# The layer norm's constant as a 33rd column of the squares, in the last stage of a convolution, attention and experts kernel

### What does this kernel compute?

```python
def _ln_t(v, eps=1e-05):
    m = jnp.mean(v, axis=-1, keepdims=True)
    s = jnp.var(v, axis=-1, keepdims=True)
    return (v - m) / jnp.sqrt(s + eps)
...
    x = x + _L0_conv_ref(_gn(x), ...)
    t = _to_tokens(x)
    t = t + _L1_attn_ref(_ln_t(t), ...)
    t = t + _L1_ffn_ref(_ln_t(t), router_w, router_b, expert_w, expert_b)
    x = _from_tokens(t, x)
```

### What was edited?

The tile SQ gets 33 columns instead of 32 per token. GpSimd writes C x LN_EPS into the 33rd once, early in `attend`; ScalarE writes the squares into the first 32. The sum over 33 columns is then C times the variance plus the constant, so the TENSOR_SCALAR that scaled it and added the constant is left out. The square root takes its input with a scale of 1/C, and the Newton step carries 1/C in its constant. The same is done for image 0 in `attend` and for the other 15 in `finish`.

```diff
-def newton_rsqrt(link, eng, r, v, t):
+def newton_rsqrt(link, eng, r, v, t, scale=1.0):
     link(eng.tensor_tensor(t, r, r, ALU.mult))
-    link(eng.scalar_tensor_tensor(out=t, in0=t, scalar=-0.5, in1=v, op0=ALU.mult, op1=ALU.mult))
+    link(eng.scalar_tensor_tensor(out=t, in0=t, scalar=-0.5 * scale, in1=v, op0=ALU.mult, op1=ALU.mult))
...
-                 sb("T1", [P, 4, NC, C]), sb("XH", [P, NC, C]), sb("SQ", [P, NC, C]), sb("Z16", [P, NC, G, C], F16),
+                 sb("T1", [P, 4, NC, C]), sb("XH", [P, NC, C]), sb("SQ", [P, NC, C + 1]), sb("Z16", [P, NC, G, C], F16),
...
             def finish_weights_zero():
                 for t in (fin.wv, fin.wv0, fin.wz, fin.wz0):
                     nc.gpsimd.memset(t[:], 0.0)
+                nc.gpsimd.memset(fin.SQ[:, :, C:C + 1], C * LN_EPS)
...
                 if 0 < n < N:
                     act.wait_ge(t1_cen, n + 1)
-                    nc.scalar.activation(SQ[:], XH[:], ACT.Square).then_inc(t1_sq, 1)
+                    nc.scalar.activation(SQ[:, :, 0:C], XH[:], ACT.Square).then_inc(t1_sq, 1)
                     act.wait_ge(t1_var, n + 1)
-                    nc.scalar.activation(lrs[:], lvar[:], ACT.Sqrt).then_inc(t1_std, 1)
+                    nc.scalar.activation(lrs[:], lvar[:], ACT.Sqrt, scale=1.0 / C).then_inc(t1_std, 1)
...
                     dve.wait_ge(t1_sq, n + 1)
-                    link(nc.vector.tensor_reduce(lvar[:], SQ[:], AX.X, ALU.add))
-                    nc.vector.tensor_scalar(lvar[:], lvar[:], 1.0 / C, LN_EPS, ALU.mult, ALU.add).then_inc(t1_var, 1)
+                    nc.vector.tensor_reduce(lvar[:], SQ[:], AX.X, ALU.add).then_inc(t1_var, 1)
                     dve.wait_ge(t1_std, n + 1)
                     link(nc.vector.reciprocal(lrs[:], lrs[:]))
-                    newton_rsqrt(link, nc.vector, lrs[:], lvar[:], ltmp[:])
+                    newton_rsqrt(link, nc.vector, lrs[:], lvar[:], ltmp[:], 1.0 / C)
```

More of the change, by code:

```diff
@@ L1320, in _ @@
                         act.wait_ge(fin.t1_cen, 1)
-                        nc.scalar.activation(fin.SQ[:], fin.XH[:], ACT.Square).then_inc(fin.t1_sq, 1)
+                        nc.scalar.activation(fin.SQ[:, :, 0:C], fin.XH[:], ACT.Square).then_inc(fin.t1_sq, 1)
             act.wait_ge(fin.t1_var, 1)
-            nc.scalar.activation(fin.lrs[:], fin.lvar[:], ACT.Sqrt).then_inc(fin.t1_std, 1)
+            nc.scalar.activation(fin.lrs[:], fin.lvar[:], ACT.Sqrt, scale=1.0 / C).then_inc(fin.t1_std, 1)
             keep(N - 1, NT - 1)
@@ L1442, in first_tokens @@
                 dve.wait_ge(fin.t1_sq, 1)
-                link(nc.vector.tensor_reduce(fin.lvar[:], fin.SQ[:], AX.X, ALU.add))
-                nc.vector.tensor_scalar(fin.lvar[:], fin.lvar[:], 1.0 / C, LN_EPS, ALU.mult, ALU.add).then_inc(fin.t1_var, 1)
+                nc.vector.tensor_reduce(fin.lvar[:], fin.SQ[:], AX.X, ALU.add).then_inc(fin.t1_var, 1)
                 dve.wait_ge(fin.t1_std, 1)
                 link(nc.vector.reciprocal(fin.lrs[:], fin.lrs[:]))
-                newton_rsqrt(link, nc.vector, fin.lrs[:], fin.lvar[:], fin.ltmp[:])
+                newton_rsqrt(link, nc.vector, fin.lrs[:], fin.lvar[:], fin.ltmp[:], 1.0 / C)
                 link(nc.vector.tensor_tensor(fin.XH[:], fin.XH[:], per_token(fin.lrs[:]), ALU.mult))
```

### What does the profiler show before the change?

One profiled execution on the slowest core, in us unless ns is written; L12 is line 12 of the kernel. 1 busy time (PEld: TensorE's weight loads), 2 busy tenths in 40 slices (PEclk: granted clock), 3 DMA queues, 4 the chain that ended last, 5 costly groups with the idle time before them and its releaser, 6 DMA issues. The chain is left out here.

```text
span 2668.6 us, 46972 instructions
## 1 busy us (share of the span) xinstructions
PE 2402.8 (90%) x18454; PEld 974.8 (37%) x18454; DVE 2313.6 (87%) x4140; ACT 1593.7 (60%) x2090; POOL 407.9 (15%) x456
## 2 busy tenths in 40 slices
PE   3889888379999999999999999999999998898887
PEld 1344343112222222222222222222222223787875
DVE  5486875699999999999999999999999993899997
ACT  1153343337777777777777777777777777243333
POOL 0021121300000001000000000000000000566666
PEclk9999999579999999999999999999999999677777
DMA  7797793510202212202012022021020001233230
GB/s 170 172 272 206 211 272 101 168 43 1 61 1 61 61 68 61 54 9 61 19 43 62 1 61 61 1 61 39 24 61 1 25 25 52 70 110 104 80 110 25
DMA packets 68110, 206.29 MB, mean 77 GB/s; under 512 B 20630, under 2 KB 33554, under 8 KB 61234
## 3 DMA queue, kind: packets, MB, share of 16 engines
q1 hardware_dynamic: 64034, 185.27, 25.2%
q0 software_dynamic: 3040, 15.57, 1.6%
q10 hardware_dynamic: 816, 2.46, 0.3%
HBM read 80.14 MB, written 61.31 MB: 53 GB/s over the span
## 5 line engine op out<-in xcount | busy, mean ns | idle before, releaser
L1395 DVE TENSOR_REDUCE at_XM<-at_psX 128x1 f32<-128x448 f32 x2688 | 1546.1, 619 | 88.7 <-PE at_psX L1220 68.0
L1301 ACT ACTIVATE at_PR<-at_psS 128x896 f32<-128x896 f32 x1344 | 1163.4, 915 | 455.8 <-PE at_psS L1196 453.9
L1238 PE MATMUL at_psV<-at_PR,at_V 128*32 128x448 f32 x5376 | 645.2, 552 | 0.1
L1196 PE MATMUL at_psS<-at_US,at_KS 128*128 128x448 f16 x2688 | 636.3, 356 | 1.0 <-ACT at_PR L1301 0.7
L1220 PE MATMUL at_psX<-at_KS,at_US 64*128 64x448 f16 x1344 | 489.7, 364 | 65.2 <-DVE at_XM L1395 43.0
L1220 PE MATMUL at_psX<-at_KS,at_UH 64*128 64x448 f16 x1344 | 489.7, 364 | 0.0
L1220 PEld LDWEIGHTS at_psX<-at_KS,at_US 64*128 64x128 f16 x1344 | 124.6, 93 | 719.7 <-DVE at_XM L1395 660.2
L1196 PEld LDWEIGHTS at_psS<-at_US,at_KS 128*128 128x128 f16 x2688 | 201.6, 98 | 272.0 <-ACT at_PR L1301 114.1
L1358 POOL CAST at_mrow<-at_mt 7x128 f16<-7x128 f32 x64 | 17.9, 279 | 1609.9 <-DVE at_mt L1414 1257.0
L1713 POOL TENSOR_TENSOR fi_WE<-fi_WE 128x256 f32<-128x256 f32 (+1 forms) x224 | 214.4, 983 | 99.6 <-DVE fi_WE L1767 99.4
L414 PE MATMUL psA<-sb_stacks,sb_lhs 128*32 128x448 f32 x1568 | 158.4, 550 | 6.2 <-DVE sb_X L882 6.2
(11 more groups left out here) (217 smaller groups left out, 1997.0 us busy)
## 6 DMA issues: line engine op xcount, KB each, us to landing
sums<-at_O SPq DMA_DIRECT2D x16, 1568.0 KB, 6.3
fi_SUMS<-sums SPq DMA_DIRECT2D x16, 1568.0 KB, 6.8
sb_stacks<-sb_T SPq DMA_DIRECT2D x64, 270.5 KB, 6.9
sb_stacks<-sb_Xp SPq DMA_DIRECT2D x64, 248.8 KB, 6.9
sb_stacks<-sb_Xp SPq DMA_DIRECT2D x64, 248.0 KB, 6.0
sb_stacks<-sb_T SPq DMA_DIRECT2D x64, 172.5 KB, 7.8
at_KS<-key_stacks SPq DMA_DIRECT2D x32, 208.0 KB, 6.8
fi_RES<-residual SPq DMA_DIRECT2D x16, 400.0 KB, 7.3
```

The lines of the kernel that those rows point to most:

```text
L1196: last = nc.tensor.matmul(psS[:, at % 2, k, 0:TILE], KS[:, b, (2 * c + k) * P:(2 * c + k + 1) * P], US[:, b, t * TILE:(t + 1) * TILE], sta ...
L1238: last = nc.tensor.matmul(psV[C * q:C * q + C, 0:TILE], V[:, b, G * k + q, :], PR[:, (n * 2 * STEPS + 2 * q4 + q // 2) % PRS, q % 2, :], s ...
L1301: nc.scalar.activation(PR[:, f % PRS], psS[:, at % 2, :, 0:TILE], ACT.Exp).then_inc(p_ready, 1)
L1395: nc.vector.tensor_reduce(o, psX[:, (at + j) % 3, 0:TILE], AX.X, ALU.max).then_inc(x_done, 1)
```

### What were the times without the change?

| what | value |
|---|---|
| time, median of 3 runs | 2670.52 us (2670.18 to 2671.5) |
| the profiled execution's own time | 2670.73 us |
| its span in the trace | 2668.6 us |
| busy over the span: TensorE, VectorE | 2402.8 us (90%), 2313.6 us (87%) |
| busy over the span: ScalarE, GpSimd | 1593.7 us (60%), 407.9 us (15%) |
| granted TensorE clock over the span | 0.93 |

### What did the forecast say?

In the last stage VectorE's norm or TensorE's matmuls bound each image; the norm only where TensorE waits for Z16. 7 x 0.45 + 3 x 0.22 = 3.8 us, kept as 3.5 us, gave 2667.0 us, range 2664.4 to 2670.2 us.

### Did it help?

Run time stayed within half a per cent, down by 0.33%.

| | before | changed |
|---|---|---|
| time, median (lowest to highest), same chip | 2671.5 us (2670.07 to 2673.12) | 2662.15 us (2658.87 to 2666.97) |
| ratio to before, 95% interval | | 0.9967 [0.9957, 0.9976] |
| span of the profiled execution | 2668.6 us | 2663.2 us |

The change makes the kernel faster by 0.33%, about 8.8 us by the ratio (6.4 to 11.5 us by its interval; the medians are 9.35 us apart).

The account below looks back on a forecast made before the run.

Parts of the forecast that it names:

- the operation stood on the path: Last stage, VectorE's layer norm: removing the 0.54 us TENSOR_SCALAR lets the square root follow its table load, gaining 0.45 us per norm.
- the 33rd column hides under the table load: Sum of squares: the extra column lengthens it by about 0.03 us, most of which hides under the square root's table load.
- the norm of image 0 gains nothing: Attention stage: this norm waits for ScalarE's last exponentials, so nothing was counted for it.
- the cap: Last stage: an image gains the smaller of 0.45 us and TensorE's wait for Z16; five TensorE-bound images gain nothing.
- The clock's pattern: TensorE's granted clock changes within the last stage and shifts a little with image length; 3.8 us was lowered to 3.5 us.
- the strongest way to a slower time: Last stage: a shifted clock pattern makes TensorE bound every image, 6 us more, 2676.5 us; chance of slower 0.05.
- the capped sum: Last stage: seven waits of 0.45 us or more and three of 0.22 us, 3.8 us in all.

### Why the forecast had the direction right and the size too small

The main cause of the gain is the TENSOR_SCALAR that no longer stands between the sum of the squares and the square root. The square root now starts 0.48 us earlier, at the end of its table load, in 13 of the last stage's 15 norms; in the other two TensorE, late itself, makes VectorE late for the sum. Where TensorE is early enough for every image that is 15 x 0.48 = 7.2 us, and the two comparisons of the whole change, 8.8 and 7.2 us, are of that size. With the operation put back and the rest of the change kept, the kernel took 2670.63 us against 2670.57 us before (ratio 1.0001); the operation out without the 33rd column gained 2.9 us (0.3 to 5.6) in one set of runs and in another, beside the whole change on one chip, had the same ratio as it (0.9973 each); and with half of TensorE's projection left out of both kernels the change was worth 7.2 us, with each image's transposes about 0.49 us earlier.

In what follows Z16 is the normed tokens that TensorE transposes, the gates are the routing weights behind whose last operation each image's step starts, and an image is early when TensorE stands ready for the transposes before Z16 is done.

Point by point:

- That the operation stood on the path and the square root would then start at the end of its table load: right. Forecast were 0.45 us a norm, allowing 0.05 us for the start; the square root started 0.02 us behind the load, so it is 0.48 us.
- That the 33rd column hides under the table load: right. The sum of 825 instead of 800 elements took 1.00 us instead of 0.97 us and still ended 0.02 to 0.08 us ahead of the load in the 13 images on time. The memset took 0.135 us in the attention stage, at 521 us (that stage runs from about 510 to 2257 us, 65% of the span, not the 80% given with the kernel).
- That the norm of image 0 gains nothing: right. There the square root waits for ScalarE's exponentials; the gates of image 0 were done at 2272.57 us before and 2272.56 us after. In the traces of all eight runs they are done 18.3 to 18.4 us behind the start of the last exponential, with the operation or without it.
- The step that failed is the cap. The forecast gave each image the smaller of 0.45 us and the wait of TensorE read from one trace of the kernel before, seven times 0.45 us, three times 0.22 us and nothing for five images, 3.8 us. The guess of the waits' sizes was not at fault: that trace has six of 0.66 us, one of 1.81 us and three of 0.22, 0.27 and 0.40 us, which with the cap of 0.45 us give 4.0 us. But those waits are not fixed margins. TensorE needed 1.87 us for the first 16 chunks of a projection at the high clock, and 3.46 us at the low one; where the clock stayed high over these and most of the next 8, it was ready about 12.1 us behind the gates, with or without the operation, and elsewhere 12.4 to 14.1 us behind. Which image is of which sort changes from run to run. For an image of the late sort the cap is true: with the first 16 chunks at 2.49 us before and 2.52 us after, the transposes began 12.96 and 12.98 us behind the gates. But the images ready at 12.1 us were 5 in each of the two traces with the operation and the full projection, and 8, 9, 4 and 10 in the four without the operation. By the same traces 14 images of the stage took 344.1 us with the operation and 338.8 us without it, in the mean: 5.3 us less, where the cap on the waits read gives 3.6 us for these images. With half of the projection left out of both kernels they took 7.2 us less.
- The clock's pattern was named in the forecast as a small loss and as the strongest way to a slower time. The slower time did not come: no kernel without the operation was slower than the kernel before. Nor was it a loss against the capped sum; it is one against the full 7.2 us. What TensorE's full projection adds over the half one is, in 14 images, 1.0 us before, 2.1 us with the operation put back, and 3.3, 1.3, 6.9 and 2.6 us in the four traces without the operation: 1.6 us and 3.5 us in the mean. So by these few traces TensorE takes back some 2 of about 7 us in the last stage. The comparisons of whole kernels, 8.8 us (6.4 to 11.5) and 7.2 us (4.8 to 9.6) for the change, 2.9 us (0.3 to 5.6) and 7.2 us (4.8 to 9.6) for the operation alone, scatter too much to tell that loss from none.
- Not settled: how much of the 8.8 us of the first comparison, beyond 7.2 us, is more than chance. The first exponentials of the attention, ahead of which the change alters no instruction but that memset, start at 565.7 to 568.6 us in the three traces with the operation and at 561.7 to 566.9 us in the five without it, so some microseconds of a comparison can come from a stretch that the change does not touch. Not settled either: whether it is the image's length of 23.7 to 23.9 us that holds the clock's pattern in place for many images. The traces show the two together (4 to 10 images ready at 12.1 us in a row without the operation, 1 or 2 with it), but no run here varied the length by itself.

### What carries over to other kernels?

A wait read from one trace is a fixed margin only if the engine that waits runs the same in each repetition; where its granted clock differs between repetitions, price the change from the capped sum as the low end up to the full shortening times the repetitions (here 4.0 and 7.2 us for 15 images; the traces gave 5.3 us for 14 of them). To test which holds, thin out the rival engine's work in both kernels and compare the pair: here that gave the path's own gain, 0.49 us an image, with TensorE's wait the same 27.1 us in both. And a step that is shortened behind a parallel load ends at that load: now the square root follows its table load by 0.02 us in 13 of 15 images, so a shorter sum would gain nothing more there.

### What did the runs show of the hardware that was not expected?

At the same place of successive, equal steps the granted clock of TensorE does not repeat. Within a step it is at 1.00 over the sums of the experts (2418 to 2428 us of the changed kernel) and at 0.50 over the projection's last 26 chunks (2409.4 to 2414.9 us of the kernel before); where in the projection it falls drifts. Over the projection's first 3 us its mean went from 0.95 to 0.57 over five steps of 24.2 to 24.8 us, or stood at 0.93 to 1.00 for eight steps of 23.7 to 23.95 us, and a single step with 0.50 there lasted 26.0 us, some 2 us more than its neighbours. That is one part of the scatter of single times, 8 us for the changed kernel; another lies ahead of the last stage, where the gates of image 0 came between 2268.7 and 2275.8 us in the traces of all eight runs.
